# Partial tiles dealt out by largest remainder in a cross-attention and mixture-of-experts kernel, with the quarters written out and the expert output buffered twice

## The chip, the cores and the metric

The kernel runs on one core of a Trainium2 chip. The metric is device time in microseconds (us), the median of several executions. TensorE does matrix multiplications (PE in the profile, its weight loads PEld), VectorE (DVE) elementwise work and reductions, ScalarE (ACT) functions such as tanh, GpSimd (POOL) a few small operations and the indirect transfers, and SyncE (SP) issues the other transfers.

## The reference

Two residual blocks run over 2048 tokens of 256 numbers (2 x 1024). The first is a cross-attention against 77 text tokens; for every token f and text token t it needs a tanh over 256 features, 2048 x 77 x 256 in all:

```
h   = tanh(txt_proj[:, None] + feat_proj[:, :, None] + b)
rho = einsum('bftd,d->bft', h, w)        # masked, then softmax over t
x   = x + tanh(g_xattn) * (w_s * layernorm(x) + b_s)
```

where `w_s` and `b_s` are tanh of sums over the attended text. The second is a mixture of eight experts, each token going to its best two:

```
probs = softmax(layernorm(x) @ router_w.T);  vals, idx = top_k(probs, 2)
for e in range(8):
    out += sum(where(idx == e, vals, 0)) * (gelu(xn @ w1[e].T) @ w2[e].T)
```

with w1 of 1024 x 256 per expert. `tanh(g_ffn) * out` is added to x.

## The kernel before

**Attention.** The tokens are cut in four quarters of 512. A quarter is 40 blocks: block k handles four text tokens (the last two blocks one) for one half of the features. VectorE writes the sums of text and feature projections (`sum_block`, L769, one instruction of 128x512 per text token, a *unit*), ScalarE takes the tanh of the whole block (L478), and TensorE multiplies by w into the score bank `rho` (`rho_block`, L573). Four block buffers (`hbuf`, HB = 4) go round, so the sum of block k waits for the rho of block k - 4. In some blocks VectorE leaves out the fourth unit and ScalarE does it itself, with the text projection as its bias (L480): these are ScalarE's own biases, in every third block of quarter 0, in the first 30 of quarter 1 and the first 27 of quarters 2 and 3.

**Settling a quarter.** While quarter q runs, the scores of quarter q - 1 are settled by a chain of small steps between the blocks: `scores_out` (VectorE copies rho), `turn_scores` (TensorE), `mask`, `exp` (ScalarE), `gates`, `tanh` (ScalarE), `x1`, `stats`, `root` (GpSimd, L423), `x2`, `turn_x2` (TensorE), `x2T`, `logits` (TensorE), `top2`, `exp_router` (ScalarE) and `count` (TensorE), `place`, `scatter` (GpSimd, L431: each token's row to two places of a scratch in HBM, sorted by expert), and `table`: which expert and which 128 rows each coming tile takes. Tables `PE_S`, `ACT_S` and `DVE_S` say after which block a step stands. Each engine works through its own list in order.

**Expert tiles.** A tile is 128 rows of one expert. SyncE loads its rows (`xs_load`, L352) and w1 (1 MB, L356); TensorE transposes them (`turn_x`, L609), multiplies by w1 (`up`, L620, two halves), ScalarE applies gelu (L498), TensorE multiplies by w2 (`down`, L631, two halves), VectorE scales by the gate (`y_out`, L925) into the one buffer `y_sb`, and GpSimd adds the result to the output by an indirect transfer (`add`, L441). Adds are made one after another: each waits for the one before (`added`). `keep_meta` (L929) waits for the add of two tiles ago. Only whole tiles are taken while the attention runs; `table` hands out 3, 4 and 4, so tile 0 is an empty one, tiles 1 to 8 go up in quarters 2 and 3 (`PE_F`, `ACT_F`, `DVE_F`), and tiles 9 to 41 after the attention. Quarters 2 and 3 are one body run twice (`Fori`). After the attention the last quarter is settled while tiles 9 to 14 run; then 128 zero rows are written behind each expert's rows (the pads, L381), since the last table holds partial tiles. From tile 15 on a loop runs two tiles a turn:

```
def step(this, following, ...):          # TensorE
    up(i, par, count, 0); up(i, par, count, 1); mid()
    turn_x(*following)
    down(i - 1, 1 - par, 0, e); down(i - 1, 1 - par, 1, e)
```

Of the kernel before, what the change touches and what calls it, by code (L numbers as in the profile page):

```python
# [44 lines left out]
def full_tiles(n):  # L45
    return -(-(2 * n * QT - E * (P - 1)) // P)


MAX_TILES = (2 * NTOK + E * (P - 1)) // P
FQ = 4  # L50
FC = 6
TA = 1 + 2 * FQ
TB = TA + FC

TABLE_TILES = (FQ - 1, FQ, FQ, TB - 3 * FQ)
SURE = 0
for _n, _q in zip(TABLE_TILES, (1, 2, 3, 3)):
    SURE = min(SURE + _n, full_tiles(_q))
NT_LAST = MAX_TILES - SURE
TE = TB + NT_LAST  # L60

CAP = NTOK + P
NFILL = TE - 1 - 2 * NTOK // P
NROWS = E * CAP + NFILL * P
# [3 lines left out]
S_LINKS = 27  # L70
P_LINKS = 1
R_LINKS = 11
# [25 lines left out]
def flamingo_moe(nc, x, ctxT, mask, columns, scalars, Ws, W, router, w1, w2, out):  # L98
    with ExitStack() as ctx:
# [3 lines left out]
        def sem(name):  # L103
# [109 lines left out]
        r_link = sem("r_link")  # L213
        var1_ok = sem("var1_ok")
# [59 lines left out]
        def steps(**at):  # L274
            table = {k: (m, name) for name, ks in at.items() for m, k in enumerate(ks)}
            assert len(table) == FQ * len(at)
            return table

        PE_F = steps(up0=(4, 11, 19, 29), up1=(5, 12, 20, 30), down0=(7, 14, 22, 32), down1=(8, 15, 23, 33))
        PE_X = {6: 0, 13: 1, 27: 2, 31: 3}  # L280
        ACT_F = steps(gelu=(6, 13, 21, 31))
        DVE_F = steps(x=(10, 17, 30, 35), meta=(9, 16, 27, 36), y=(12, 19, 28, 37))


        DIRECT = (range(0, NBLK, 3), range(30), range(27))

        def summed(q, k):

            n = CG if k // DC < RS - 1 else T - CG * (RS - 1)
            return n, n - (1 if n == CG and k in DIRECT[q if isinstance(q, int) else -1] else 0)  # L290

        def tile(q, m):

            return FQ * (q - 2) + 1 + m, (1 + m) % 2, FQ // 2 * (q - 2) + (m + 2) // 2

        def tile_at(i):
            return i, i % 2, (i + 1) // 2

        def tile_pair(n, u):

            return TB + 2 * n + u, (TB + u) % 2, n + (TB + u + 1) // 2

        PAIRS = (TE - 1 - TB) // 2
        assert (TE - 1 - TB) % 2 == 0 and FQ % 2 == 0

# [3 lines left out]
        def _(sp):  # L309
# [14 lines left out]
            for n in range(NFILL):  # L324
                r0 = E * CAP + n * P
                sp.dma_start(scratch[r0:r0 + P, :], pad[:]).then_inc(fill_in, 16)

            def res_load(q, first=False):
                if first:
# [4 lines left out]
                sp.dma_start(x_res[:], x_rows[:, bass.ds(TPQ * q, TPQ), :]).then_inc(xres_in, 16)  # L334
# [707 lines left out]
```

## Time and profile before

| | |
|---|---|
| median of the timed runs | 660.47 us (659.48 to 662.09, 3 runs) |
| the profiled execution | 665.57 us, its span 663.8 us |
| busy: PE / DVE / ACT / POOL | 83% / 54% / 54% / 18% |
| quarters 1, 2, 3 by ScalarE's first tanh and last | 97.7 to 177.1, to 277.3, to 376.2 us |
| after the attention | 378.0 to 663.8 us |

A stretch of the span is read by itself: ScalarE is nearly always busy up to 376 us, TensorE from 440 us on. The granted clock of TensorE has two levels, 1.2 and 2.4 GHz; 1.00 in a row is the upper one for the whole stretch.

### The profile page before, as it was taken

The numbers are of one execution on the slowest core, as the hardware profiler recorded it, in microseconds if no ns is written. First come the engines' busy times: TensorE is split into PE (matmuls) and PEld (weight loads), VectorE is DVE, ScalarE is ACT, GpSimd is POOL, SyncE is SP. The second block draws the span as 40 slices with busy tenths as digits, with TensorE's granted clock in tenths as the row PEclk, the third lists the DMA queues.
The fourth block names the chain that finished last, engine by engine and source line by source line (L and its number), as shares of the span: only waits on it lengthen the run. The fifth ranks groups of instructions, "written<-read, shape, count | busy, mean of one in ns | idle before, by whom it ended". The sixth has DMA issues, their size and how long they took to land. (4 is left out here: it accounts for less than half of the span.)

```text
span 663.8 us, 10960 instructions
## 1 busy us (share of the span) xinstructions
PE 548.8 (83%) x3506; PEld 355.1 (54%) x3507; DVE 355.8 (54%) x1093; ACT 360.6 (54%) x324; POOL 116.5 (18%) x98
## 2 busy tenths in 40 slices
PE   3778686766678888779888897869999999999993
PEld 2212121120134454235454487759998888888883
DVE  4899998988876867777767475111111111111110
ACT  0699999999988977998977722111111111111110
POOL 2000000013001142101142112511112211111221
PEclk9798898787989978999978998979999999999998
DMA  4006900004203115203015235655555555555542
GB/s 118 32 1 268 349 28 0 33 17 139 85 1 95 27 67 183 79 0 110 8 67 180 79 112 160 195 170 165 159 162 170 174 183 177 163 159 159 167 150 25
DMA packets 31181, 76.66 MB, mean 115 GB/s; under 512 B 4369, under 2 KB 23825, under 8 KB 24881
## 3 DMA queue, kind: packets, MB, share of 16 engines
q1 hardware_dynamic: 23520, 66.32, 29.4%
q0 software_dynamic: 7632, 9.98, 7.9%
q8 instruction: 15, 0.25, 0.2%
q14 instruction: 14, 0.11, 0.1%
HBM read 61.91 MB, written 14.38 MB: 115 GB/s over the span
## 5 line engine op out<-in xcount | busy, mean ns | idle before, releaser
L478 ACT ACTIVATE hbuf<-hbuf 128x1536 f32<-128x1536 f32 (+2 forms) x160 | 247.8, 1577 | 24.2 <-DVE hbuf L769 23.8
L769 DVE TENSOR_SCALAR hbuf<-featT,txtb 128x512 f32<-128x512 f32 (+1 forms) x519 | 215.9, 483 | 36.2 <-PE rho L573 28.7
L573 PE MATMUL rho<-hbuf,wpad 128*32 128x512 f32 x1232 | 178.4, 658 | 64.6 <-ACT hbuf L480 35.3
L498 ACT ACTIVATE hgT<-h_ps 128x1024 f32<-128x1024 f32 x41 | 42.0, 1025 | 239.0 <-PE h_ps L620 224.2
L631 PE MATMUL y_bank<-w_sb,hgT 128*128 x672 | 162.7, 394 | 9.6 <-issue 7.5
L620 PEld LDWEIGHTS h_ps<-xsT,w_st 128*128 128x128 f32 x1312 | 160.1, 200 | 19.1 <-issue 17.5
L620 PE MATMUL h_ps<-xsT,w_st 128*128 128x128 f32 x1312 | 163.8, 284 | 0.0
L631 PEld LDWEIGHTS y_bank<-w_sb,hgT 128*128 128x128 f32 x672 | 127.2, 195 | 45.1 <-issue 29.1
L441 POOL DMA_INDIRECT out<-y_sb,meta x42 | 71.5, 1702 | 380.6 <-DVE y_sb L925 284.2
L573 PEld LDWEIGHTS rho<-hbuf,wpad 128*32 128x32 f32 x1232 | 30.0, 113 | 168.7 <-ACT hbuf L480 80.3
L480 ACT ACTIVATE hbuf<-featT,txtb 128x512 f32 (+1 forms) x97 | 68.6, 707 | 0.0
L918 DVE COPY xsT<-xsT_bank 128x256 f32<-128x256 f32 x41 | 17.4, 423 | 81.7 <-PE xsT_bank L609 74.5
L929 DVE COPY meta<-xs 128x9 f32<-128x9 f32 x41 | 7.2, 175 | 96.1 <-DMA out<-y_sb,meta 96.1
L925 DVE TENSOR_SCALAR y_sb<-y_bank,meta 128x256 f32<-128x256 f32 x42 | 20.3, 484 | 51.0 <-PE y_bank L631 23.7
L431 POOL DMA_INDIRECT row_scratch<-rows,slot x32 | 33.3, 1042 | 43.6 <-DVE slot L876 35.1
L609 PE MATMUL xsT_bank<-ident,xs 128*128 128x128 f32 x82 | 16.4, 282 | 5.3 <-DMA xs<-row_scratch 5.3
L562 PE MATMUL misc<-hgT,W_sb 128*128 128x512 f32 x32 | 17.3, 671 | 4.1 <-DVE hgT L756 4.1
L419 POOL TENSOR_TENSOR rstd<-var,negh 128x4 f32<-128x4 f32 x4 | 4.6, 1144 | 66.6 <-DVE var L745 66.6
L609 PEld LDWEIGHTS xsT_bank<-ident,xs 128*128 128x128 f32 x82 | 10.1, 145 | 11.4 <-issue 5.9
L423 POOL TENSOR_TENSOR rstd<-var,negh 128x4 f32<-128x4 f32 x4 | 5.5, 1381 | 51.5 <-DVE var L824 51.5
L562 PEld LDWEIGHTS misc<-hgT,W_sb 128*128 128x128 f32 x32 | 6.1, 210 | 15.1 <-issue 9.1
L554 PE MATMUL misc<-ident,rows 128*128 128x128 f32 x32 | 7.6, 415 | 4.8 <-DVE rows L750 4.8
(121 smaller groups left out, 183.7 us busy)
## 6 DMA issues: line engine op xcount, KB each, us to landing
w_st<-in_w SPq DMA_DIRECT2D x41, 1024.0 KB
w_sb<-in_w SPq DMA_DIRECT2D x8, 1024.0 KB, 14.1
xs<-row_scratch SPq DMA_DIRECT2D x41, 132.5 KB
row_scratch<-pad SPq DMA_DIRECT2D x17, 132.5 KB, 19.1
hgT<-in_x SPq DMA_DIRECT2D x4, 512.0 KB, 3.6
x_res<-in_x SPq DMA_DIRECT2D x4, 512.0 KB, 6.1
out<-x_res SPq DMA_DIRECT2D x4, 512.0 KB
out<-y_sb,meta POOLq DMA_INDIRECT x42
```

What stands on the lines that cost most here:

```text
L431: g.indirect_dma_start(out=scratch, out_offset=bass.IndirectOffsetOnAxis(ap=slot[:, k, t:t + 1], axis=0), in_=rows[:, t, :], in_offset=Non ...
L441: g.indirect_dma_start(out=out, out_offset=bass.IndirectOffsetOnAxis(ap=meta[:, par, 0:1].bitcast(I32), axis=0), in_=y_sb[:], in_offset=No ...
L478: ins = s.activation(h, h, ACT.Tanh)
L480: ins = s.activation(hbuf[:, k % HB, j, :], featT[:, c, bass.ds(q, 1), :].rearrange("p o t -> p (o t)"), ACT.Tanh, bias=txtb[:, c, bb, CG ...
L498: s.activation(hgT[:, par].rearrange("p c k -> p (c k)"), h_ps[:], ACT.Gelu).then_inc(hg_ok, 1)
L562: ins = t.matmul(misc[e][:], W_sb[:, c, e * P:(e + 1) * P], xnT[:, c, :], start=(c == 0), stop=(c == DC - 1))
L573: ins = t.matmul(rho[32 * j:32 * j + 32, :], wpad[:, c, 31 - r:63 - r], hbuf[:, k % HB, j, :], start=(k == 0), stop=(last and c == DC - 1) ...
L609: ins = t.transpose(xsT_ps[:, c * P:(c + 1) * P], xs[:, par, c * P:(c + 1) * P], ident[:])
L620: ins = t.matmul(h_ps[:, k * P:(k + 1) * P], w1_st[:, par, c, k * P:(k + 1) * P], xsT[:, c, :], start=(c == 0), stop=(c == DC - 1))
L631: ins = t.matmul(y_ps, hgT[:, par, c, :], w2_sb[:, bass.ds(e, 1), c, :], start=(c == 0), stop=(c == HC - 1))
L769: ins = v.tensor_scalar(hbuf[:, k % HB, j:j + 1, :], featT[:, c, bass.ds(q, 1), :], txtb[:, c, bb, CG * r + j:CG * r + j + 1], None, ALU.add)
L925: v.tensor_scalar(y_sb[:], y_ps, meta[:, par, bass.ds(e + 1, 1)], None, ALU.mult).then_inc(y_ok, 1)
```

## The change

- **Tiles.** A quarter's table may now hold partial tiles: after the whole tiles of each expert come single tiles with what is left, largest first (`ranks`, then `table`). Tables hold 5, 6 and 6 tiles, then 23: 40 tiles and no empty one. Pads are now written in quarters 1 and 2 also. A tile may mix in zero rows; the gate of the tile's expert is picked by `tab_o` in `x_out`.
- **Twelve tiles go up during the attention** (0 to 11), from block 22 of quarter 1, every 8 blocks: up halves at u and u + 2, gelu at u + 6, down halves at u + 12 and u + 14. Tiles 12 to 39 follow it.
- **Quarters written out**, `rho` in two banks, and the settling steps put into blocks 3 to 16, each now ahead of the block's sum. `exp` and `tanh` stand between the parts of ScalarE's blocks 2 and 4, `exp_router` behind block 10.
- **y twice.** `y_sb` has two buffers and `meta` four, so `y_out` waits for the add of two tiles ago; adds still wait for each other.
- **Own biases** in the first 27 blocks of quarters 1, 2 and 3 alike.
- 17 fills of 128 rows at the start become one. The last loop runs four tiles a turn.

```diff
-TABLE_TILES = (FQ - 1, FQ, FQ, TB - 3 * FQ)
+TABLES = (5, 6, 6)
+BASE = (0, 5, 11, 17)
-        rho = bank("rho")
+        rho = [bank("rho0"), bank("rho1")]
-        PE_S = {0: "turn_scores", 13: "turn_x2", 15: "logits", 18: "count"}
-        ACT_S = {6: "exp", 8: "tanh", 19: "exp_router"}
-        DVE_S = {5: "mask", 8: "gates", 10: "x1", 12: "stats", 14: "x2", 17: "x2T", 20: "top2",
-                 22: "place", 24: "table"}
+        PE_S = {4: "turn_x2", 5: "logits", 7: "count"}
+        ACT_S = {(2, 0): "exp", (4, 0): "tanh", (10, 1): "exp_router"}
+        DVE_S = {3: ("scores_out",), 4: ("mask",), 5: ("gates",), 6: ("x1", "stats"), 8: ("x2",), 9: ("x2T",),
+                 10: ("top2",), 11: ("place",), 14: ("ranks",), 16: ("table",)}
-        PE_F = steps(up0=(4, 11, 19, 29), up1=(5, 12, 20, 30), down0=(7, 14, 22, 32), down1=(8, 15, 23, 33))
-        PE_X = {6: 0, 13: 1, 27: 2, 31: 3}
-        ACT_F = steps(gelu=(6, 13, 21, 31))
-        DVE_F = steps(x=(10, 17, 30, 35), meta=(9, 16, 27, 36), y=(12, 19, 28, 37))
+        UP = tuple(62 + 8 * i for i in range(5)) + tuple(106 + 8 * i for i in range(7))
+        TURN = (59,) + tuple(u + 3 for u in UP[:4]) + tuple(u - 5 for u in UP[5:]) + (UP[-1] + 3,)
+        DOWN = tuple(u + 12 for u in UP[:4]) + (102,) + tuple(u + 12 for u in UP[5:])
+        GELU = tuple(u + 6 for u in UP)
+        XOUT = tuple(t + 5 for t in TURN)
+        YOUT = tuple(d + 7 for d in DOWN)
-        DIRECT = (range(0, NBLK, 3), range(30), range(27))
+            return n, n - (1 if k < 27 else 0)
...
+            x1_store(3)
+            for i in range(15, 17):
+                xs_load(i, i % 2)
+            pads(2)
+            settled(3, 3)
+            xs_load(SURE, SURE % 2)
...
             def add(i, slot4):
...
-                pool.wait_ge(y_ok, y_count)
                 pool.wait_ge(added, add_count)
...
+                    if q and k in DVE_S:
+                        for step in DVE_S[k]:
+                            settle(step, q - 1, (q - 1) // 2)
+                    for name, i in DVE_TILE.get(NBLK * q + k, ()):
...
+                    sum_block(q, k, q // 2)
...
+            def x_out(i, slot4):
+                dve.wait_ge(xsT_ps_ok, i + 1)
                 v.tensor_copy(xsT[:].rearrange("p c k -> p (c k)"), xsT_ps).then_inc(xsT_ok, 1)
-            def y_out(i, par):
+                if not (isinstance(i, int) and i < 4):
+                    dve.wait_ge(added, 16 * (i - 2))
+                v.tensor_copy(meta[:, slot4, 0:1], xs[:, slot4 % 2, D:D + 1])
...
+            def y_out(i, slot4):
                 dve.wait_ge(y_ps_ok, i + 1)
-                dve.wait_ge(added, 16 * (i + 1))
...
+                    dve.wait_ge(added, 16 * i)
```

In the settling of quarter 0 (during quarter 1), VectorE's list around `top2` and `place`. Before, from the copy of the logits (L840) to the first instruction of `place` (L857):

```order
L840 COPY lg<-misc 128x32
L842 MAX top<-lg 128x8 x4
L845 MAX_INDEX topi<-top,lg 128x8 x4
L847 CAST topf<-topi 128x8
L849 TENSOR_TENSOR pick<-iota,topf 128x32 x2
L851 TENSOR_TENSOR dl<-lg,top 128x32
L852 TENSOR_TENSOR pick<-pick 128x32
L769 TENSOR_SCALAR hbuf<-featT,txtb 128x512 x6
L857 TENSOR_REDUCE zs<-dl 128x4
```

Now the same steps:

```order
L892 COPY lg<-misc 128x32
L894 MAX top<-lg 128x8 x4
L897 MAX_INDEX topi<-top,lg 128x8 x4
L899 CAST topf<-topi 128x8
L901 TENSOR_TENSOR pick<-iota,topf 128x32 x2
L903 TENSOR_TENSOR dl<-lg,top 128x32
L904 TENSOR_TENSOR pick<-pick 128x32
L818 TENSOR_SCALAR hbuf<-featT,txtb 128x512 x3
L909 TENSOR_REDUCE zs<-dl 128x4
```

Between the two steps stood the sums of two blocks (21 and 22, six units); now stands that of one (10), and the sum of block 11 comes behind `place`. ScalarE's `exp_router`, for which `place` waits, stood behind block 19 and now stands behind block 10.

The first tile on TensorE's list, in the loop body before (`h_ps` is the up product, `rho` one block a row, REGISTER_ALU computes an address):

```order
L620 MATMUL h_ps<-xsT,w_st 128x128 x8
L569 REGISTER_ALU
L573 MATMUL rho<-hbuf,wpad 32x512 x4
L620 MATMUL h_ps<-xsT,w_st 128x128 x8
L569 REGISTER_ALU
L573 MATMUL rho<-hbuf,wpad 32x512 x4
L609 MATMUL xsT_bank<-ident,xs 128x128 x2
```

Now, in quarter 1 from block 22 on:

```order
L662 MATMUL h_ps<-xsT,w_st 128x128 x8
L614 MATMUL rho<-hbuf,wpad 32x512 x8
L662 MATMUL h_ps<-xsT,w_st 128x128 x8
L614 MATMUL rho<-hbuf,wpad 32x512 x4
L650 MATMUL xsT_bank<-ident,xs 128x128 x2
L614 MATMUL rho<-hbuf,wpad 32x512 x20
```

The halves of an up stood one block apart and stand two apart now; the gelu stood one block behind the second half and stands four behind it.

## Rows read from the trace of the kernel before

**Rows 1.** Busy times by stretch: us, busy us of each engine (instructions), TensorE's clock, DMA

```profile
97.72:177.06 79.34, 54.37 (x347) 11.19 (x343) 69.06 (x213) 76.26 (x74) 10.34 (x9) 0.87 0.16 57
177.06:277.32 100.26, 84.03 (x545) 42.78 (x541) 73.71 (x225) 85.01 (x78) 18.93 (x13) 0.91 0.24 74
277.32:376.24 98.92, 83.77 (x545) 42.86 (x541) 73.21 (x224) 85.03 (x79) 18.37 (x13) 0.91 0.25 75
...
476.47:646.51 170.04, 164.73 (x1098) 150.76 (x1099) 23.74 (x66) 22.25 (x22) 33.81 (x22) 1.00 0.56 168
```

**Rows 2.** ScalarE's waits for gelu inputs: total us, times, longest (quarter 2; quarter 3)

```profile
ACT hgT L498 <- PE h_ps L620: 11.0, 4, 4.5
...
ACT hgT L498 <- PE h_ps L620: 5.6, 3, 4.1
```

**Rows 3.** ScalarE: timeline of quarter 1 (start, us); the gelus by line

```profile
101.70 1.47 ACT L478 ACTIVATE hbuf<-hbuf 128x1536 f32<-128x1536 f32 x1
...
103.68 1.47 ACT L478 ACTIVATE hbuf<-hbuf 128x1536 f32<-128x1536 f32 x1
...
177.07 1.28 ACT L478 ACT_TABLE_LOAD   x1
178.37 1.48 ACT L478 ACTIVATE hbuf<-hbuf 128x1536 f32<-128x1536 f32 x1
...
L498 ACT ACTIVATE hgT<-h_ps 128x1024 f32<-128x1024 f32 x41 | 42.0, 1025 | 239.0 <-PE h_ps L620 224.2 <-remote 10.6 <-issue 4.3
```

**Rows 4.** VectorE: timeline of quarter 1, around x1, stats and place

```profile
117.02 0.23 DVE L808 TENSOR_SCALAR wt<-wt,tg 128x8 f32<-128x8 f32 x1
...
119.42 2.47 DVE L769 TENSOR_SCALAR hbuf<-featT,txtb 128x512 f32<-128x512 f32 x6
121.80 1.40 DVE L819 BATCH_NORM_STATS2 stats<-x_res 128x6 f32<-128x256 f32 x4
...
123.79 2.46 DVE L769 TENSOR_SCALAR hbuf<-featT,txtb 128x512 f32<-128x512 f32 x6
...
142.13 0.18 DVE L857 TENSOR_REDUCE zs<-dl 128x4 f32<-128x32 f32 x1
...
144.97 2.57 DVE L769 TENSOR_SCALAR hbuf<-featT,txtb 128x512 f32<-128x512 f32 x6
```

**Rows 5.** Timeline behind the attention, until the first tile of the last table

```profile
378.05 0.69 DVE L781 COPY tmp<-rho 128x512 f32<-128x512 f32 x1 [3.46 <-PE rho L573]
...
395.34 1.09 PE L587 MATMUL misc<-ident,rows 128*128 128x128 f32 x8 [1.39 <-DVE rows L830]
...
400.52 1.95 PE L593 MATMUL misc<-rT,x2T 128*128 128x8 f32 x16 [0.52 <-DVE x2T L836]
...
412.67 0.17 DVE L876 CAST slot<-slotf 128x8 int32<-128x8 f32 x1
...
423.57 9.19 SPq L381 DMA_DIRECT2D row_scratch<-pad  x8
...
437.71 0.69 PE xsT_bank L609 x2
```

**Rows 6.** The chain that ended last: two tiles at 450 us; timeline at 575 us

```profile
447.39 3.46 PE y_bank L631 x16
450.85 3.57 PE h_ps L620 x32
454.63 3.46 PE y_bank L631 x16
...
575.46 1.55 POOL L441 DMA_INDIRECT out<-y_sb,meta  x1 [6.29 <-DVE y_sb L925]
...
581.09 0.17 DVE L929 COPY meta<-xs 128x9 f32<-128x9 f32 x1 [3.56 <-DMA out<-y_sb,meta]
```

**Rows 7.** The end of the same chain

```profile
646.67 3.47 PE y_bank L631 x16
...
652.15 3.75 DMA out<-y_sb,meta
```

More of the change, by code:

```diff
@@ L41, with worst_case @@
 EPS = 1e-5
[L45 to L53, printed above, removed]
-TABLE_TILES = (FQ - 1, FQ, FQ, TB - 3 * FQ)
[L56 to L60, printed above, removed]
+TABLES = (5, 6, 6)
+BASE = (0, 5, 11, 17)
+SURE = 17
+def worst_case():
+    lost = {0}
+    for n, q, base in zip(TABLES, (1, 2, 3), BASE):
+        after = set()
+        for w in lost:
+            left = 2 * QT * q - P * base + w
+            for f in range(max(0, -(-(left - E * (P - 1)) // P)), left // P + 1):
+                short = n - f
+                if short <= 0:
+                    after.add(w)
+                elif q == len(TABLES):
+                    raise AssertionError("a partial tile in the last early table")
+                else:
+                    least = -(-short * (left - P * f) // E)
+                    after |= set(range(w, w + max(0, P * short - least) + 1))
+        lost = after
+    return SURE + max((2 * NTOK - P * SURE + w + E * (P - 1)) // P for w in lost)
+NT = worst_case()
+NT_LAST = NT - SURE
+TABLES = TABLES + (NT_LAST,)
 CAP = NTOK + P
-NFILL = TE - 1 - 2 * NTOK // P
-NROWS = E * CAP + NFILL * P
+PADROW = E * CAP
+NROWS = PADROW + P
 META = 1 + E
 ROW = D + META
-S_LINKS = 27
 P_LINKS = 1
-R_LINKS = 11
+FIRST_Q, FIRST_K = 1, 22
 def in_register(eng, value):
@@ new lines, in flamingo_moe @@
+        ACT_TILE = {g: i for i, g in enumerate(GELU) if g < LAST}
+        DVE_TILE = {}
+        for name, places in (("x", XOUT), ("y", YOUT)):
+            for i, g in enumerate(places):
+                if g < LAST:
+                    DVE_TILE.setdefault(g, []).append((name, i))
+        assert sum(len(v) for v in PE_TILE.values()) == 5 * EARLY + 1 - 3
+        assert len(ACT_TILE) == EARLY - 1 and sum(len(v) for v in DVE_TILE.values()) == 2 * EARLY + 1 - 3
+        DIRECT0 = range(0, NBLK, 3)
@@ L323, in _, with res_load @@
             sp.wait_ge(pool_const, POOL_CONSTS)
[L324 to L329, printed above, removed]
+            sp.dma_start(scratch[PADROW:NROWS, :], pad[:]).then_inc(fill_in, 16)
+            def res_load(q):
+                if q == 0:
                     sp.wait_ge(setup_ps, 4)
@@ L392, in _ @@
+            for i in range(LOOP_END, NT):
+                xs_load(i, i % 2)
         @block.gpsimd
@@ L997, in _ @@
-            step(TA, TA % 2, before=("scores_out", "mask"), middle=("gates",), behind=("x1", "stats"))
-            step(TA + 1, (TA + 1) % 2, middle=("x2",), behind=("x2T",))
-            step(TA + 2, TA % 2, middle=("top2",), behind=("place",))
-            table(NQ, TB, NT_LAST, full=False)
-            for i in range(TA + 3, TB):
-                step(i, i % 2)
-            with dve.Fori(0, PAIRS) as n:
-                for u in range(2):
-                    step(*tile_pair(n, u)[:2])
-            step(TE - 1, (TE - 1) % 2, following=False)
@@ L1007, in _ @@
-            y_out(TE - 1, (TE - 1) % 2)
+            dve.wait_ge(feat_sb_ok, 1)
+            quarter(0)
+            dve.wait_ge(feat_sb_ok, DC * NQ)
+            for q in range(1, NQ):
+                quarter(q)
+            x_out(12, 0)
+            settle("scores_out", 3, 1)
+            y_out(10, 2)
+            settle("mask", 3, 1)
+            settle("gates", 3, 1)
+            x_out(13, 1)
+            settle("x1", 3, 1)
+            settle("stats", 3, 1)
+            y_out(11, 3)
+            x_out(14, 2)
@@ new lines, in _ @@
+            settle("x2", 3, 1)
+            y_out(12, 0)
+            settle("x2T", 3, 1)
+            settle("top2", 3, 1)
+            x_out(15, 3)
+            settle("place", 3, 1)
+            y_out(13, 1)
+            settle("ranks", 3, 1)
+            settle("table", 3, 1)
+            x_out(16, 0)
+            y_out(14, 2)
+            x_out(17, 1)
+            y_out(15, 3)
+            x_out(18, 2)
+            y_out(16, 0)
+            with dve.Fori(0, QUADS) as n:
+                for u in range(1, 5):
+                    x_out(SURE + 1 + u + 4 * n, (SURE + 1 + u) % 4)
+                    y_out(SURE - 1 + u + 4 * n, (SURE - 1 + u) % 4)
@@ L1011 @@
+            for i in range(LOOP_END, NT):
+                if i < NT - 1:
+                    x_out(i + 1, (i + 1) % 4)
+                y_out(i - 1, (i - 1) % 4)
+            y_out(NT - 1, (NT - 1) % 4)
 def kernel(**inputs):
```

534 lines of the change are left out of this document (272 added, 262 removed).

## The prediction

> **What bounds the kernel now.** I read the span by stretches first. In quarters 1, 2 and 3 ScalarE is busy for 76.26 of 79.34, 85.01 of 100.26 and 85.03 of 98.92 us, VectorE for 69.06, 73.71 and 73.21, TensorE (whose busy time counts overlapped work) for 54 to 84 [rows 1]. So ScalarE is the bound up to 376 us, and what it loses is its waits: 3.1, 15.3 and 13.9 us. The list of its waits says which: in quarter 2, 11.0 us are gelus waiting for the up product, four times, and in quarter 3 three such waits make 5.6 [rows 2]. VectorE is not far behind ScalarE in quarter 1; that will matter.
>
> Behind the attention, TensorE is busy for 164.73 of 170.04 us between 476.47 and 646.51, at a granted clock of 1.00 [rows 1]. But it isn't its own bound there. At 450 us two downs start 7.24 us apart (447.39 and 454.63), a down of 3.46 and an up of 3.57 with a short turn between [rows 6]; in the later stretch 22 tiles take 170.04, 7.73 each. The timeline at 575 us tells why: an add starts at 575.46, and the copy of `meta` that waits for its landing stands at 581.09, 5.63 us later [rows 6]. One buffer of y means that y_out, add and landing follow one another: 5.63 and some 2 us for copy, scaling and hand-over make the 7.7. Between these two regimes lies the settling of the last quarter: from the last rho (378.02) to the turn of tile 15 (437.71) 59.7 us pass [rows 5].
>
> **The change, part by part.** I work with differences against the profiled execution (span 663.8, 665.6 with what lies around it, 5.1 above the median of 660.47), and put them on the median.
>
> *ScalarE's work in the quarters.* A block with an own unit takes 1.98 us (101.70 to 103.68), a gelu 1.02 of which about 1.0 is added, a table load 1.28 [rows 3]. Quarter 1 gets two gelus and one load (+3.3) and three own units fewer (some 0.2 each, -0.6): 76.2 + 2.7 = 78.9. Quarter 2 keeps four gelus and four loads, 85.0. Quarter 3 has five gelus, 86.1. Over the program loads go from 13 to 14. On a load row and rule differ: the next instruction starts 1.30 us after the load's start (177.07, 178.37) [rows 3]. The Trainium skill (ScalarE: Activation LUTs, What ACT_TABLE_LOAD costs) has 1.28 us and a drain of 1.38 us for every switch; by it the sum would be 1.4 us higher, and the trace shows no such drain.
>
> *Gelu waits.* Halves of an up now stand two blocks apart and the gelu four blocks behind, 8 us of ScalarE's time instead of 2. TensorE needs 1.8 us for a half (3.57 for both [rows 6]), so it will have done both. I take these waits as gone: 11.0 in quarter 2, and in quarter 3 most of the 13.9 idle.
>
> *The settling, packed.* This is where the change costs. Per quarter VectorE's steps were 69.06 - 124 units x 0.41 (2.47 for six [rows 4]) = 18.2 us, spread over blocks 3 to 24; now they stand in blocks 3 to 16. `place` has 16 instructions in 2.84 us (142.13 to 144.97 [rows 4]), 0.18 each; `ranks` and `table` have 31, so 5.5 in place of 2.8 by the 17 of the old table. Nothing in the trace has their shapes; the lower bound is 4.5 (0.145 each), the upper 8 (wide ones double). So VectorE has 21 us of steps and 14 sums of 1.23, together 38 us, and its waits inside (for exp, the logits, exp_router): it idled for 10.3 in the old quarter 1 [rows 1], I take half. ScalarE needs 28 us for those 14 blocks. Its lead of sums is worth 3 at the start. The hold is 38 + 5 - 28 - 3 = 12, with small parts 12.5.
>
> Two pieces can be checked singly. `place` waits for `exp_router`, which now follows block 10, and the sum of block 11 follows `place`: ScalarE must stand for 2.84 + 1.23 = 4.1 us, in each quarter, and no buffer covers it. Likewise x1 and stats, 2.40 and 1.99 [rows 4], stand ahead of sum 6, while ScalarE has 2.5 us of work in hand: 3 us.
>
> In quarter 2 gelus and loads fall among these blocks (+5.9 for ScalarE) and x_out and y_out too (+2.5 to 3 for VectorE): a hold of 9.5; in quarter 3, 11.5. Quarters become 91.4, 94.5 and 97.6, together 283.5 against 278.5: **+5.0**. The packing of steps costs what the moved gelus give back. A down half that now stands between the last two rhos adds **+1.7**.
>
> *The last settling.* From the last rho TensorE has: half a down 1.7, the four score turns 0.6 (eight take 1.09 [rows 5]), two ups, two downs and turns 14.5, eight turns 1.1, half an up 1.8, logits 1.95 [rows 5], the other half 1.8: 23.5. Then a gelu of 1.0, a load of 1.3 and the short exp_router on ScalarE, and `place` 2.84: done at 29 us, against 34.8 before (412.84 less 378.02 [rows 5]). From the first pad (423.57) to the turn of the first tile 14.1 us passed; the pads follow `place` by about 2 now, since the loads queued ahead of them on SyncE (tiles 15 and 16) are let go before. So the first tile of the last table is turned at 45, against 59.7: **-14.5**. TensorE's own work until then is up to tile 16, some 40 us, so it idles 5 us. `ranks` and the wider last table (6 to 9 us) run beside the pads and the scatter; if they took over 14 they would be late next.
>
> *The tiles behind it.* 23 tiles from tile 17 on, where 27 stood. With two buffers the add chain needs only add to add: 5.63 plus about 0.8 to start the next, under 7.24; and a load of w1 no longer starts together with the add, which shortens it. So the pitch is TensorE's 7.24. The first five tiles as before; then 18 x 7.24 = 130.3 for 170.0: **-39.7**. At the end the last y_out doesn't wait for the add before it (its landing takes 3.75 [rows 7]): of the 17.15 us from 646.67 to the end about **-1.5**.
>
> Sum: 5.0 + 1.7 - 14.5 - 39.7 - 1.5 = -49. **660.5 - 49 = 612 us** (a span of 615).
>
> **What costs nothing.** The 17 fills, the pads of quarters 1 and 2 and their scatters run on queues while ScalarE works; a tile's rows are loaded 4 to 8 us before its turn by the same durations (the closest is tile 0 in quarter 1: pads 14 us behind `place`, the turn eight blocks behind it). The second bank of rho lets TensorE start a quarter without waiting for the copy, 0.7 [rows 5]; ScalarE has blocks in hand there.
>
> **The rivals.**
> 1. *The holds stay as they were.* If VectorE's lead covers the packed steps but for 3.1, 4.3 and 4.3 us (before, without gelu waits [rows 1, 2]), the quarters lose 22 less: 590. For it speaks that four buffers are 8 us of ScalarE's work; against it the order, in which `place` alone costs 4.1. Chance 0.15.
> 2. *The adds still set the pitch.* They remain serial; at 7.73 the 18 tiles take 8.8 more: 621. It needs an add of 7.7 from start to next start; the longest landing seen at 575 us is 5.63 with a load beside it. Chance 0.15.
> 3. *VectorE's idle time stays on top of its work.* It idled 26.5 and 25.7 us in quarters 2 and 3, much of it for TensorE, which now gets more tiles. With 5 more of work, quarters of 105 and 104: 17 more, 629. Chance 0.12.
> 4. *Slower: the settling isn't overlapped at all.* If sums could not be slotted in, the chain of 34.8 us would stand in every quarter: 71 more than reckoned, 683. It decides once each quarter loses 16.3 us more than I reckon. Against it: fourteen sums stand between the steps on VectorE's list. Chance 0.03.
>
> **How the numbers follow.** My forecast has 0.5, its own range 604 to 621 (the bounds of `ranks` and `table`, 3 us a quarter, and of the last settling, 5). 0.05 is left for mixtures. The range 598 to 630 leaves out most of rival 1 and rival 4, about 2 in 10. What can be told from no change is about 0.5%, 3.3 us. Faster by more: all but rival 4 and a mixture, 0.95; the same 0.02; slower 0.03.
>
> **What would show it.** Right: quarters near 91, 95 and 98 between ScalarE's first and last tanh; a stop of 4 us on ScalarE right behind each `exp_router`; no gelu waits over 1 us; the turn of tile 17 about 45 us behind the last rho; downs 7.24 apart from there on, and POOL's adds waiting for y, not VectorE for adds. Wrong: a quarter over 100 or under 85, a pitch over 7.5, or pads that start 5 us behind `place`.

## The result and the profile after

The changed kernel takes 634.99 us (median of 8 runs, 633.02 to 635.71); the kernel before, on the same chip, takes 661.16 (658.81 to 662.38). The ratio is 0.960, with a 95% interval of 0.958 to 0.962. The change gains 26 us where 49 were forecast, and the time lies 5 us above the upper end of the range. The profiled span is 633.4 us. The profiled execution from which the forecast was worked out lies 5.1 us above the median of the kernel before, that of the changed kernel (635.25) 0.3 above its own, so between these two executions the change gains 30 us and not 26.

I cut the span where the prediction did. The first three rows below are quarters 1 to 3, from ScalarE's first tanh in quarter 1, and from its last tanh of the quarter before in the others, to its last (they answer to [rows 1]), the next is a part of the tiles' stretch, and the last three are the packed stretch of each quarter, from the end of sum 2 to the end of sum 16. Columns are as in [rows 1].

```profile
97.28:191.56 94.28, 66.29 (x416) 24.34 (x412) 73.35 (x238) 79.34 (x74) 9.63 (x9) 0.84 0.23 80
191.56:292.58 101.02, 84.70 (x567) 43.37 (x566) 77.80 (x250) 85.15 (x79) 18.60 (x14) 0.95 0.31 93
292.58:395.76 103.18, 88.67 (x594) 48.32 (x593) 78.17 (x252) 86.14 (x80) 18.21 (x14) 0.93 0.28 85
...
472.00:620.00 148.00, 148.00 (x1018) 139.41 (x1018) 24.08 (x100) 21.50 (x21) 30.94 (x20) 1.00 0.59 170
...
99.99:145.21 45.22, 28.92 (x160) 9.97 (x160) 37.45 (x144) 30.40 (x33) 9.63 (x9) 0.74 0.22 72
196.66:247.57 50.91, 38.51 (x251) 21.11 (x250) 39.91 (x153) 37.16 (x39) 13.23 (x11) 0.93 0.30 90
298.39:348.78 50.39, 39.14 (x255) 22.51 (x254) 39.88 (x150) 34.43 (x36) 13.20 (x11) 0.90 0.28 90
```

ScalarE's work is what was reckoned: 79.3, 85.2 and 86.1 us (forecast 78.9, 85.0, 86.1). Its quarters are not: 94.3, 101.0 and 103.2 against 91.4, 94.5 and 97.6, together **15.0 us too long**. In the packed stretch VectorE's work is also what was reckoned (37.5, 39.9, 39.9; forecast 38 and 40.5 to 41). What is left of these rows, 45.22 - 37.45 and so on, is VectorE's idle time: **7.8, 11.0 and 10.5 us, where I had put 5**. What ScalarE loses by it is read from the same rows, 45.22 - 30.40 and so on: 14.8, 13.8 and 16.0 us, where the holds of the forecast were 12.5, 9.5 and 11.5. That is 11.0 of the 15.0. ScalarE's own work is 0.6 of the rest, and 3.3 lie outside the packed stretch, nearly all of it ahead of blocks 0 and 1 of quarters 2 and 3.

The timeline of quarter 3 shows two of these idles, and the end of the attention (start, us, engine and line; in brackets the idle time before and what ended it; sum 9 and rho 5 in the text are the sum of block 9 and the rho of block 5):

```profile
313.76 1.49 ACT L514 ACTIVATE hbuf<-hbuf 128x1536 f32<-128x1536 f32 x1 [3.50 <-DVE hbuf L818]
316.26 1.97 PE L628 MATMUL misc<-ident,rows 128*128 128x128 f32 x8 [6.70 <-DVE rows L882]
320.72 1.07 PE L614 MATMUL rho<-hbuf,wpad 128*32 128x512 f32 x8
321.85 1.28 DVE L818 TENSOR_SCALAR hbuf<-featT,txtb 128x512 f32<-128x512 f32 x3 [2.90 <-PE rho L614]
326.73 1.27 DVE L818 TENSOR_SCALAR hbuf<-featT,txtb 128x512 f32<-128x512 f32 x3
328.04 1.48 ACT L514 ACTIVATE hbuf<-hbuf 128x1536 f32<-128x1536 f32 x1 [2.78 <-DVE hbuf L818]
330.15 1.28 ACT L537 ACT_TABLE_LOAD   x1
331.44 0.23 ACT L537 ACTIVATE dl<-dl 128x32 f32<-128x32 f32 x1
331.70 0.19 DVE L909 TENSOR_REDUCE zs<-dl 128x4 f32<-128x32 f32 x1 [3.70 <-ACT dl L537]
335.86 1.48 ACT L514 ACTIVATE hbuf<-hbuf 128x1536 f32<-128x1536 f32 x1 [4.19 <-DVE hbuf L818]
...
401.41 1.04 PE L614 MATMUL rho<-hbuf,wpad 128*32 128x512 f32 x2
402.50 0.69 DVE L833 COPY tmp<-rho 128x512 f32<-128x512 f32 x1 [3.12 <-PE rho L614]
431.93 11.67 SPq L368 DMA_DIRECT2D row_scratch<-pad  x8
448.75 0.44 PE L650 MATMUL xsT_bank<-ident,xs 128*128 128x128 f32 x2 [4.22 <-DMA xs<-row_scratch]
```

At 326.73 VectorE writes the sum of block 10; from 328.00 it stands 3.70 us, until `exp_router` is done. `exp_router` stands behind the tanh of block 10, which needs that very sum, so sum, tanh (2.1), table load (1.28), exponential, `place` and the next sum run one behind another, and ScalarE then stands 4.19. Earlier, TensorE stands 6.70 us at `turn_x2` for x2 (316.26), with half an up and rho 5 behind it, so that the sum of block 9 waits 2.90. At the end the last rho is done at 402.46, 6.7 us behind ScalarE's last tanh at 395.76; 3.5 was forecast.

What follows the last rho takes 633.4 - 402.46 = 230.9 us, where before it took 663.8 - 378.02 = 285.8: 54.8 less, against 55.7 forecast. Tile 17 is turned at 448.75, 46.3 us behind the last rho (forecast 45). The chain that ended last then shows (start, us) TensorE alone, each tile 7.24 us:

```profile
472.64 3.46 PE y_bank L674 x16
476.10 3.57 PE h_ps L662 x32
479.67 0.22 PE xsT_bank L650 x2
...
617.32 3.47 PE y_bank L674 x16
...
622.20 3.87 DMA out<-y_sb,meta
```

### The profile page after: what moved, and what is told of

Read it like the earlier page. It is cut to its first block, busy times and chain, and to the rows that moved or that the text cites. A ratio compares the mean times of both kernels' runs of the same rounds, so it can differ in the third digit from the quotient of the medians.

```text
span 633.4 us, 10253 instructions
## 1 busy us (share of the span) xinstructions
PE 528.2 (83%) x3440; PEld 343.2 (54%) x3441; DVE 369.1 (58%) x1205; ACT 360.5 (57%) x321; POOL 109.4 (17%) x96
## 4 chain that ended last, share of the span: by engine, by line
PE 51%; DVE 24%; ACT 17%; issue 3%; SPq 2%; DMA 2%; POOL 0%; DVEq 0%; POOLq 0%
PE h_ps L662 19%; PE y_bank L674 18%; ACT hbuf L514 12%; DVE hbuf L818 12%; PE rho L614 8%; ACT hbuf L520 3%; PE misc L603 2%; PE misc L634 1%; PE xsT_bank L650 1%; PE misc L628 1%; ACT hgT L543 1%; SPq L367 1%; DVE stats L871 1%; DVE x_res L866 1%; DVE stats L790 1%
## 5 line engine op out<-in xcount | busy, mean ns | idle before, releaser
L818 DVE TENSOR_SCALAR hbuf<-featT,txtb 128x512 f32<-128x512 f32 x522 | 216.6, 482 | 44.8 <-PE rho L614 44.2
L614 PE MATMUL rho<-hbuf,wpad 128*32 128x512 f32 x1232 | 175.3, 645 | 51.0 <-ACT hbuf L520 26.9
L662 PEld LDWEIGHTS h_ps<-xsT,w_st 128*128 128x128 f32 x1280 | 154.3, 197 | 26.3 <-issue 25.0
L662 PE MATMUL h_ps<-xsT,w_st 128*128 128x128 f32 x1280 | 159.2, 283 | 2.2 <-issue 2.2
L674 PE MATMUL y_bank<-w_sb,hgT 128*128 x640 | 152.5, 389 | 0.8 <-DVE y_sb L997 0.8
L674 PEld LDWEIGHTS y_bank<-w_sb,hgT 128*128 128x128 f32 x640 | 119.7, 194 | 33.5 <-issue 18.8
L471 POOL DMA_INDIRECT out<-y_sb,meta x40 | 63.4, 1584 | 232.6 <-DVE y_sb L997 210.4
L520 ACT ACTIVATE hbuf<-featT,txtb 128x512 f32<-128x512 f32 x94 | 66.4, 707 | 0.0
L628 PE MATMUL misc<-ident,rows 128*128 128x128 f32 x32 | 6.9, 387 | 20.1 <-DVE rows L882 20.1
L628 PEld LDWEIGHTS misc<-ident,rows 128*128 128x128 f32 x32 | 5.6, 201 | 22.9 <-DVE rows L882 22.8
```

Source lines behind the costliest of these rows:

```text
L471: g.indirect_dma_start(out=out, out_offset=bass.IndirectOffsetOnAxis(ap=meta[:, slot4, 0:1].bitcast(I32), axis=0), in_=y_sb[:, slot4 % 2, ...
L520: ins = s.activation(hbuf[:, k % HB, j, :], featT[:, c, q, :], ACT.Tanh, bias=txtb[:, c, bb, CG * r + j:CG * r + j + 1])
L614: ins = t.matmul(rho[q % 2][32 * j:32 * j + 32, :], wpad[:, c, 31 - r:63 - r], hbuf[:, k % HB, j, :], start=(k == 0), stop=(last and c == ...
L662: ins = t.matmul(h_ps[:, k * P:(k + 1) * P], w1_st[:, par, c, k * P:(k + 1) * P], xsT[:, c, :], start=(c == 0), stop=(c == DC - 1))
L674: ins = t.matmul(y_ps, hgT[:, par, c, :], w2_sb[:, bass.ds(e, 1), c, :], start=(c == 0), stop=(c == HC - 1))
L818: ins = v.tensor_scalar(hbuf[:, k % HB, j:j + 1, :], featT[:, c, q:q + 1, :], txtb[:, c, bb, CG * r + j:CG * r + j + 1], None, ALU.add)
```

## The experiments on the quarters

Two theories were set against each other. **V**: VectorE's packed steps, each with its wait for another engine, hold back the sums and so ScalarE. **T**: TensorE, which has more tiles than before and stands for x2, sets the time of the quarters. Times are medians; the changed kernel has 635.0, and each ratio is to runs of the kernel before on the same chip. Two runs further down that leave the quarters of the changed kernel as they are took 635.69 and 634.73, so the medians can be set side by side.

**exp_router one block earlier.**

```diff
-        ACT_S = {(2, 0): "exp", (4, 0): "tanh", (10, 1): "exp_router"}
+        ACT_S = {(2, 0): "exp", (4, 0): "tanh", (9, 1): "exp_router"}
```

> The changed kernel with exp_router one block earlier on ScalarE, behind block 9 in place of block 10. Theory V (VectorE's packed steps hold ScalarE; place stands 2.3, 3.7 and 3.7 us for exp_router, which stands behind the tanh of block 10): place starts right behind the sum of block 10, the stop before block 11 falls from 4.4, 5.8, 5.7 to about 2 us, the quarters shorten by 2.3 + 3.7 + 3.7 = 9.7: 625. Theory T (TensorE, which stands 6.7 us for x2 in each quarter and trails ScalarE to the quarter's end, sets the time): ScalarE waits later for what it gains here, 0 to 3 us gained: 632 to 635.

626.87 (ratio 0.950, 0.944 to 0.957): 8 us faster by this one number. The timeline of quarter 3 shows the loop opened:

```profile
318.75 1.28 ACT L537 ACT_TABLE_LOAD   x1
320.04 0.23 ACT L537 ACTIVATE dl<-dl 128x32 f32<-128x32 f32 x1
320.20 1.27 DVE L818 TENSOR_SCALAR hbuf<-featT,txtb 128x512 f32<-128x512 f32 x3
321.38 0.18 DVE L909 TENSOR_REDUCE zs<-dl 128x4 f32<-128x32 f32 x1
...
325.53 1.49 ACT L514 ACTIVATE hbuf<-hbuf 128x1536 f32<-128x1536 f32 x1 [1.93 <-DVE hbuf L818]
```

The load and the exponential fall into time in which ScalarE stood for sum 10 anyway, `place` starts right behind that sum, and the stop ahead of block 11 is 1.93 in place of 4.19 and a load. From ScalarE's first tanh of a quarter to its last the three lose 2.2, 4.0 and 3.3 us. V said 9.7; T said 0 to 3.

**turn_x2 later on TensorE.**

```diff
-        PE_S = {4: "turn_x2", 5: "logits", 7: "count"}
+        PE_S = {6: "turn_x2", 7: "logits", 9: "count"}
```

> The changed kernel with turn_x2, logits and count two blocks later on TensorE's list (behind rho 6, 7 and 9 in place of 4, 5 and 7). TensorE then does rho 5, rho 6 and half an up in the 6.7 us that it stands for x2. Theory V: only the sum of block 9, which waits for rho 5, comes some 2 us earlier in each quarter: 6 us in all, 629. Theory T: what TensorE no longer stands comes back at the quarter's end too; 2 us in quarter 1 and about 6 in quarters 2 and 3, with the last rho close behind ScalarE's last tanh (3 in place of 6.7 us): 621.

633.88 (0.962, 0.955 to 0.969): no gain that can be told, so both theories missed. The timeline of quarter 3 says where it went:

```profile
322.05 0.19 DVE L892 COPY lg<-misc 128x32 f32<-128x32 f32 x1 [3.43 <-PE misc L634]
...
326.38 1.48 ACT L514 ACTIVATE hbuf<-hbuf 128x1536 f32<-128x1536 f32 x1 [4.45 <-DVE hbuf L818]
```

Sum 9 no longer waits for rho 5, but the logits come later, `top2` waits 3.43 us for them with sum 10 behind it, and ScalarE stands at block 10 (4.45) for what it gained at block 9. TensorE's stop for x2 was cover, not cost, in this order.

**Tile work off the quarters' ends.** Tiles 2 to 4 go up two blocks later, the down of tile 5 comes two blocks later, and both halves of tile 10's down follow the attention.

```diff
-        UP = tuple(62 + 8 * i for i in range(5)) + tuple(106 + 8 * i for i in range(7))
+        UP = (62, 70, 80, 88, 96) + tuple(106 + 8 * i for i in range(7))
-        DOWN = tuple(u + 12 for u in UP[:4]) + (102,) + tuple(u + 12 for u in UP[5:])
+        DOWN = (74, 82, 92, 100, 104, 120) + tuple(u + 12 for u in UP[6:10]) + (LAST, LAST + 8)
...
+            down(10, 0, 0, e)
```

> The changed kernel with nothing but the tile work moved off the quarters' ends (tiles 2 to 4 two blocks later, tile 5's down two blocks later, both halves of tile 10's down behind the attention). On the respaced kernel this edit gave 11.3 us. If it is a gain of its own (TensorE trails by 2 us less at each quarter's end, and the steps of the settling meet TensorE free): 624 to 626. If it needs the respaced settling: the 2 us at each end alone, 629 to 631.

629.95 (0.956, 0.953 to 0.959): 5 us, the two microseconds at each end. The last rho ends 4.1 us behind ScalarE in place of 6.7.

**Both, and what they add up to.**

> The changed kernel with exp_router one block earlier (8 us alone) and the tile work off the quarters' ends (5 us alone). If these are two causes that lie apart, the gains add: 622. If they share one bound: 626 or more. If each makes room for the other, as the 11.3 us of the second on the respaced kernel would have it: 616 to 618.

622.27 (0.945, 0.943 to 0.948): the gains add (8 + 5). Its last rho ends at 388.33 in place of 402.46. The forecast had put the last rho 6.7 us behind that of before, at 384.7, which the changed kernel misses by 17.7; these two edits take back 14.1 of it.

**With turn_x2 later on top.**

> The same with turn_x2, logits and count two blocks later on TensorE as well (1 us alone). What is left to the kernel of 611 is then only place, ranks and table two, one and one blocks later. If TensorE's stop for x2 costs something once it no longer trails: 5 us less than without, 611 to 617. If it is covered by ScalarE's own stop: within 1 us of the kernel without it, and the rest is the moved place.

617.71 (0.940, 0.936 to 0.943): the edit that was worth 1 us alone is worth 4.6 here. So TensorE's stop does cost once the place loop and the trailing are gone.

**The settling respaced.** exp_router and turn_x2 as above, and three steps of VectorE later:

```diff
-                 10: ("top2",), 11: ("place",), 14: ("ranks",), 16: ("table",)}
+                 10: ("top2",), 13: ("place",), 15: ("ranks",), 17: ("table",)}
```

> Both of the above edits to the settling (exp_router behind block 9; turn_x2, logits, count behind rho 6, 7, 9), and place ahead of block 13 in place of 11, ranks ahead of 15, table ahead of 17: the sums of blocks 11 and 12 stand between the picks and place. Theory V: the stop behind exp_router goes wholly (4.4, 5.8, 5.7 us, less what moves to ranks and table, about 1 each), and 2 us at block 9: 6 us a quarter and more, 613 to 617. Theory T: the gain of the later turn_x2 alone, 621, or 629 if that is worth only 6.

622.48 (0.944, 0.937 to 0.950), well short of V and near T's 621: a part of the gain is lost while the tile work stands at the ends, as the next run shows.

**Respaced, and tile work off the ends.**

> The respaced kernel (622.5) with the tile work of the last two blocks of each quarter moved into the first blocks of the next: tiles 2, 3 and 4 two blocks later, tile 5's down two blocks later, and both halves of tile 10's down behind the attention. Theory T (TensorE trails ScalarE by 6.2 to 6.9 us at a quarter's end, which holds ScalarE at blocks 0, 1 and exp of the next for some 3 us, and puts the last rho late): it trails by 2 us less, 2 us gained at each of two boundaries and at the last rho, 616 to 617. Rival: the work moved is late all the same in blocks 0 to 6, where the steps of the settling wait for TensorE: 621 to 624.

611.21 (0.928, 0.922 to 0.934), **the fastest of all, 24 us under the changed kernel**. The same edit that gave 5 us alone gives 11 here. Its quarters 2 and 3, cut as above:

```profile
188.89:282.00 93.11, 83.83 (x565) 43.23 (x564) 76.65 (x249) 85.13 (x79) 19.89 (x14) 0.95 0.34 101
282.00:375.72 93.72, 84.68 (x599) 45.31 (x598) 77.32 (x252) 85.94 (x79) 18.77 (x14) 1.00 0.31 94
```

ScalarE does the same work as in the changed kernel in 7.9 and 9.5 us less in quarters 2 and 3. Three more tries found no more:

> The respaced kernel (622.5) with four settling steps put beside each other's waits: x1 and stats ahead of sums 6 and 7 in place of both ahead of 6; logits right behind turn_x2, ahead of rho 7; top2 ahead of sum 11 in place of 10, and exp_router inside block 10. Theory V (what holds ScalarE is sums that stand on VectorE's list behind a step that waits for another engine): the stops at blocks 9 and 10, 3.8, 5.8 and 6.7 us by quarter, fall to 2 together, and 1 us less at block 6: 5 us a quarter, 607 to 610. Theory T: TensorE has no more to give in quarters 2 and 3, 3 us in quarter 1 alone and 1 to 2 in the others: 616 to 618.

620.18 (0.942, 0.936 to 0.948), 2 us less than the respaced kernel. In quarters 2 and 3 ScalarE's waits ahead of block 9, `exp_router` and block 10 fall from 4.4 and 2.9 us to 0.7 and nothing, but those ahead of blocks 11 and 13 grow from nothing and 0.7 to 2.1 and 4.9: `count`, which I had put behind rho 10, is late, and `place` waits for it.

> Both of the last two edits at once. If both theories hold, their gains add: 602 to 605. If one bound takes over from the other: the better of the two alone.

612.39 (0.929, 0.924 to 0.933), no better than the tile edit alone.

> The kernel that was respaced and has the tile work off the quarters' ends (611.2), with stats ahead of sum 7 in place of 6 and logits right behind turn_x2; top2, place and exp_router stay. Theory V: the stop of 3.1 to 3.4 us at block 6 falls to 2.5 at blocks 6 and 7 together, and the logits come 2 us earlier, 1 to 2 us at block 10: 2 to 3 us a quarter, 603 to 606. Theory T: TensorE has the bound, 0 to 1 us a quarter: 608 to 611.

611.95 (0.927, 0.923 to 0.931): no gain. ScalarE's waits for sums fall from 22.9 to 20.1 us over the three quarters, and its waits in front of `exp_router` rise from 1.4 to 3.9.

## The experiments on the tiles' pitch

The pitch, the time from one tile to the next, came out at 7.24 as forecast. I had laid it to the second buffer of y, so I took that away:

```diff
-                    dve.wait_ge(added, 16 * i)
+                    dve.wait_ge(added, 16 * i if isinstance(i, int) and i <= SURE else 16 * (i + 1))
```

> The changed kernel with y_out of the tiles behind 17 waiting for the add of one tile ago in place of two, as with one buffer of y. If the second buffer is what took the pitch from 7.73 to 7.24, the pitch of 18 to 22 tiles goes back to 7.73: 9 to 11 us more, 645. Rival: the copy of meta that stood in that loop is gone as well, and landing (5.6 to 5.7), y_out (0.49) and hand-over to the add (0.76) make 6.9, which is under TensorE's 7.24: 0 to 2 us more, 635 to 637; the gain then came from meta's four buffers alone.

635.69 (0.964, 0.957 to 0.970), pitch 7.24: the second buffer of y is worth nothing here. The next suspects were two reads of a tile's expert number into a register, which the change had moved too: TensorE's, from ahead of the down to the start of the step, and VectorE's, which `y_out` no longer makes. TensorE's put back:

```diff
-                e = expert(i - 1)
                 up(i, par, count, 0)
...
+                e = expert(i - 1)
                 down(i - 1, 1 - par, 0, e)
```

> The changed kernel in which TensorE reads the tile's expert number right ahead of the down again (as before) and not at the start of the step. In the chain of the kernel before, TensorE has no wait for y: its tile is a down of 3.72 (in place of 3.46), an up of 3.57, a turn of 0.22 and 0.04 to 0.56 of issue. If that late read is what made 7.73 of 7.24, the pitch of 18 to 22 tiles goes back to about 7.75 with both buffers of y: 9 to 11 us more, 645. If the buffers of y or meta took the pitch down: no change, 635.

634.73 (0.962, 0.958 to 0.965), pitch 7.24, the down at 3.46 as without the edit: nothing. From the other side, in the kernel before, TensorE's read made early:

> The kernel before, one buffer of y, in which TensorE reads the expert number at the start of the step, as the changed kernel does. If TensorE's chain alone set its pitch: 7.24 in place of 7.73 over 22 to 24 tiles, 11 to 12 us less, 647. If the loop of add, landing (5.63), copy of meta (0.17), 0.77 to y_out, y_out (0.48) and hand-over (0.76), 7.8 in sum, sets it at the same time: no change, 658, with TensorE waiting for y or its rows in its place.

657.82 (0.997, 0.995 to 1.000): hardly anything, and the chain that ended last in this run is the loop of the adds (start, us):

```profile
567.12 5.50 DMA out<-y_sb,meta
572.65 0.06 DVE meta L929
...
572.85 0.30 DVEq L924
...
573.18 0.19 DVEq L924
...
573.58 0.49 DVE y_sb L925
...
574.82 5.64 DMA out<-y_sb,meta
```

An add lands 5.50 us after its start, `meta` is copied, the expert number is read (the two rows of L924, VectorE's sequencer), y is scaled, and the next add starts: 7.70 from add to add. VectorE's read made early, first by moving it inside `y_out`:

> The kernel before, with one buffer of y, in which y_out reads the tile's expert number into its register ahead of its waits and not behind them. Before, 0.76 us pass between the copy of meta and y_out, inside the loop of landing (5.63), copy (0.17), the 0.76, y_out (0.48) and hand-over (0.76). If the 0.76 is that read, the loop falls to 7.1, under TensorE's 7.24, and the pitch of 22 to 24 tiles goes from 7.73 to 7.24 with one buffer: 11 us less, 649. If the second buffer of y is what the pitch needs: no change, 659.

655.54 (0.995, 0.992 to 0.997). The edit did not do what it said: the copy of `meta`, which waits for the add, stands ahead of `y_out`, so the read still came behind it and 0.77 us stayed between the two. The adds stay 7.8 us apart, as in the kernel before; where the 3 us of this run come from, and the 3 to 4 of the next two, the runs do not show. The read moved ahead of that copy:

```diff
                     turned_x(i + 1)
+                e = dve.value_load(tab_e[0:1, bass.ds(i - 1, 1)], min_val=0, max_val=E - 1)
                 keep_meta(i, par)
```

> The kernel before, one buffer of y, in which VectorE reads the expert number ahead of the copy of meta, which waits for the same add; in the earlier run the read still stood behind that copy. The chain of the run with TensorE's early read shows the read in the loop of the adds: 0.06 + 0.31 + 0.19 and its gaps, 0.8 of 7.8. If that loop sets the pitch: 7.24 in place of 7.73 over 22 tiles, 11 us less, 647 to 649, with one buffer of y. If TensorE's late read sets a pitch of 7.7 too: 656 to 658.

655.54 (0.994, 0.992 to 0.997), the adds still 7.8 apart, and the chain is TensorE's, with issue and a longer down in it where its own late read stands:

```profile
576.69 3.57 PE h_ps L620 x32
580.26 0.22 PE xsT_bank L609 x2
580.48 0.30 issue
580.78 3.72 PE y_bank L631 x16
```

Both reads early at once, with y and `meta` as before:

> The kernel before, one buffer of y, with both reads of the expert number early: VectorE's ahead of the copy of meta, TensorE's at the start of the step. Each alone left the pitch at 7.8, the first with TensorE's chain as what ended last (down 3.72, up 3.57, turn 0.22, issue 0.3), the second with the loop of the adds. If these two are all that set it: 7.24 over 22 tiles, 11 us less than before, 647 to 649. If the rows' load, which is let go by the copy of meta and so by the add, holds the turn as well: the pitch stays above 7.5, 653 to 656, and it takes meta's own buffers to let it go.

656.66 (0.994, 0.991 to 0.998). With 0.8 us out of the loop of the adds, the loop is still 7.8, because the add has become longer:

```profile
566.50 6.31 DMA out<-y_sb,meta
...
572.84 0.18 DVE meta L930
...
573.06 0.49 DVE y_sb L926
...
574.30 6.28 DMA out<-y_sb,meta
```

What is left is the time of the loads. The copy of `meta` frees the buffer of rows, so the load of the next rows and of 1 MB of w1 behind it start when an add has landed, which is when the next add starts. In the changed kernel the copy doesn't wait for the add of the tile just ahead, and the load of w1 starts 3.9 us ahead of the add. The load of w1 in the kernel before (its add starts at 575.46 [rows 6]), then load and add in the changed kernel:

```profile
575.47 0.33 SPq L356 DMA_DIRECT2D w_st<-in_w  x1
...
575.08 0.34 SPq L384 DMA_DIRECT2D w_st<-in_w  x1
...
578.97 1.55 POOL L471 DMA_INDIRECT out<-y_sb,meta  x1 [5.69 <-DVE y_sb L997]
```

So I put that wait back, in the changed kernel from tile 18 on:

```diff
                     x_out(SURE + 1 + u + 4 * n, (SURE + 1 + u) % 4)
+                    keep(SURE + u + 4 * n, (SURE + u) % 4)
...
-                    dve.wait_ge(added, 16 * (i - 2))
+                    dve.wait_ge(added, 16 * (i - 2) if isinstance(i, int) and i <= SURE else 16 * i)
```

(`keep` is the part of `x_out` that copies `meta` and picks the gate.)

> The changed kernel in which, from tile 18 on, the copy of meta is made one tile later and waits for the add of two tiles before its own, as before; the rows' load, which the copy lets go, and the load of w1 behind it so start when that add has landed, beside the next add. In the kernel before the loads stand so, and with both reads of the expert number out of the way an add still took 6.3 from start to landing; in the changed kernel it takes 3.7 to 3.8. If this is what set the pitch: an add of 5.6 or more again and a pitch of 7.5 to 7.8, 640 to 646. If not: 7.24 and 635 to 637, and the last part of the change that could have set it is the fourfold loop itself.

650.21 (0.983, 0.974 to 0.992), 15 us slower than the changed kernel. Its adds take 6.4 us from issue to landing between 480 and 610 us, and set the pitch, which at 8.13 is above the 7.8 that I expected at most. The last two rows are an add and the load of w1 behind it:

```profile
566.85 6.37 DMA out<-y_sb,meta
...
573.25 0.08 DVE meta L990
...
573.74 0.49 DVE y_sb L1001
...
574.98 6.46 DMA out<-y_sb,meta
...
575.85 0.35 SPq L384 DMA_DIRECT2D w_st<-in_w  x1
```

The same view of the changed kernel (DMA issues from 480 to 610 us: name, queue, count, median us to landing):

```profile
out<-y_sb,meta POOLq DMA_INDIRECT x18, 3.7
```

So an add lands in 3.7 us when the load of w1 starts 3.9 us ahead of it, and in 6.3 to 6.5 when that load starts 0.7 to 0.9 us behind it; the last add of the program, behind which no load starts, takes 3.75 [rows 7] and 3.87. The Trainium skill (DMA: Bandwidth & Descriptors, Issuing engines are not separate DMA queues) says that transfers begun by SyncE and by GpSimd run on the same 16 DMA engines and interleave; the two landings agree with it.

The edit does a second thing: `keep` stands ahead of `y_out` on VectorE's list, so `y_out` again waits for the add of the tile just ahead, as with one buffer. The first run of this section showed that this wait alone costs nothing (635.69), so it takes the loads to lengthen the loop. Whether the second buffer would help where the loads stay beside the add was not run.

## Why the prediction was wrong, and where it was right

- **ScalarE's work, gelu waits**: right. Work within 0.5 us in each quarter; no gelu wait of over 1 us stands in ScalarE's list of waits in quarters 1 to 3 (before, 11.0 and 5.6 [rows 2]).
- **The settling, packed: this step failed.** Its terms for VectorE's work held. The term "its waits inside ... it idled for 10.3 in the old quarter 1, I take half" gave 5 us, the same in each quarter, and measured 7.8, 11.0 and 10.5; the holds that follow from it were 12.5, 9.5 and 11.5 and measured 14.8, 13.8 and 16.0. A share of an old idle time was no measure for a new order. The waits follow from two loops that the new order closes.
  - The first could be added up from rows. `place` stands behind sum 10, its tanh, a load and the exponential: 2.1 (a block with an own unit) + 1.28 + 0.23 is 3.6 us of VectorE's time, and 3.7 were measured in quarters 2 and 3, 2.3 in quarter 1, which has no load there. I had priced ScalarE's side of that stop, 4.1 us, rightly (4.2 to 4.3 measured) but not VectorE's own idle in front of it. The run with `exp_router` moved shows this part: 8 us.
  - The second I had not named. TensorE stands 6.7 us for x2, and what stands on its list behind `turn_x2` comes late: VectorE waits for rho 5, for half a down and for the logits, together 3.4, 3.9 and 3.5 us by quarter, all around sum 9. Moving `turn_x2` alone did not win these back (1 us); with the first loop and the tile work out of the way it gave 4.6.
  - I took gelus and loads on ScalarE as cover for VectorE in quarters 2 and 3, 3.0 and 1.0 us off the hold. Against quarter 1 the hold measured 1.0 less and 1.2 more. A load that stands inside the loop lengthens it.
- **The boundary: too small.** TensorE trails ScalarE by 6.4 to 6.9 us at the end of each quarter, where before it trailed by 1.8. It holds ScalarE ahead of blocks 0 and 1 for 1.8 us in quarter 2 and 1.0 in quarter 3 and puts the last rho 3.2 us later than forecast. The run with the tile work moved shows this part: 5 us. The two parts add (622.27), and they are 14.1 of the 17.7 us by which the last rho is late.
- **The last settling**: right, 46.3 against 45 from the last rho to the turn of tile 17; the pads start at 431.93, 1 us behind `place`.
- **The tiles behind it**: the size was right, 7.24, and the loop of the adds did set the old pitch. The reason was half right. The second buffer of y gives nothing by itself; the loads that no longer start beside the add, which the prediction names second, give all of it that the runs could tell. The add then takes 3.7, not the 5.63 that I put into the loop.
- **The end**: -1.1 us from the last down's start to the end of the span (16.1 against 17.1 [rows 7]), -1.5 forecast.
- **The base.** I took the differences from one execution, 5.1 us above its median, and put them on the median. That supposes that the changed kernel keeps the 5.1 us, and it doesn't. As far as runs of near kernels show, they lie in quarters 2 and 3: the gelus waited 20.9 us there (16.6 [rows 2], and once 4.3 that are listed as issue), and the granted clock was 0.91 in both [rows 1]. The three runs of the kernel before in which TensorE's read, VectorE's read ahead of the copy, or both are early leave the attention as it was, and there the two quarters take 189.4 to 191.7 us where 199.2 stood, with gelu waits of 11.1 to 14.1 and a clock of 0.93 to 1.00. One of them (VectorE's read ahead of the copy), cut as [rows 1]:

```profile
177.91:271.95 94.04, 77.77 (x545) 38.64 (x541) 72.82 (x225) 85.02 (x78) 19.52 (x13) 0.98 0.25 78
271.95:367.29 95.34, 79.08 (x545) 39.70 (x541) 72.59 (x224) 84.98 (x78) 18.48 (x13) 0.96 0.25 78
```

- **What the miss adds up to.** The span is 18.6 us over its forecast (633.4 against 663.8 - 49 = 614.8): 15.0 in the quarters, 3.2 at the last rho and 0.9 behind it, less 0.4 by which quarter 1 starts earlier. The median is 23.5 over; the other 4.9 are the base.
- **The rivals.** The third, that VectorE's idle time stays on top of its work (quarters of 105 and 104, 629), came nearest; I gave it 0.12. "A quarter over 100" stood among the signs that would show the forecast wrong, and two are.
- **A load's price**: the next instruction starts 1.29 us behind the load's start (330.15, 331.44), as in [rows 3]; no trace here shows the drain of 1.38 us that the Trainium skill (ScalarE: Activation LUTs, What ACT_TABLE_LOAD costs) has.

What stays open: 3.6 us of the late rho, of which the third run (turn_x2 later, last rho at 385.77) takes 2.6 more, and why the tile edit is worth 11 us on the respaced kernel and 5 without. That moving `place`, `ranks` and `table` gives 6.5 us (617.71 to 611.21) is measured; which of the three does it was not tried.

## What to carry to other kernels

When steps are packed onto an engine, write down for each step which engine it waits for and what stands on that engine ahead of the answer; if the answer needs something that this engine itself issues later or just before, the loop's length is the sum of its pieces and no other work covers it. One engine's stop may be another's cover: an edit worth nothing (turn_x2, 1 us) was worth 4.6 once `exp_router` and the tile work had moved, and one worth 5 (the tile work) was worth 11. When a chain of transfers sets a pitch, look at which other transfers start beside it and what lets them go, before giving it buffers. And when a forecast starts from one profiled execution that lies above the median, ask whether the change removes what made that execution long.

## What the runs showed that I had not expected

- The same add of 128 rows lands 3.7 us after its issue when the load of w1 starts well ahead of it and 6.3 to 6.5 when it starts just behind. Cutting 0.8 us out of a loop of adds gave nothing back, as the add took 6.3 in place of 5.5 to 5.7; the load of w1 then starts 0.7 us behind the add (574.99, 574.30), where it started with it before (575.47, 575.46).
- Reading one number into a register and using it as an address kept VectorE's `y_out` 0.75 us behind the copy ahead of it (0.30 and 0.19 in two rows of L924, and what lies between); with the read ahead of the copy 0.04 are left (573.02, 573.06). The same read on TensorE stands beside 0.3 of issue and a down of 3.72 in place of 3.46 in one stretch, and costs nothing in the changed kernel (634.73) or at 447.39 in the kernel before [rows 6], where the down behind it takes 3.46.
- In the packed stretch of quarter 1 TensorE's granted clock is 0.74 in the mean, so between its levels of 1.2 and 2.4 GHz: it has stopped for 6.7 us at `turn_x2` there, and the rho block behind the stop takes 1.94 us in place of 1.07. In quarters 2 and 3, where tiles go up as well, it is 0.93 and 0.90; in quarter 2 the half down behind the same stop takes 3.62 us in place of 1.99.
